# Edge groups of up to four slots, weights in SBUF, two sum banks and an 18-tick plan in a four-layer graph network

## The chip, the cores and the metric

The kernel runs on one core of a Trainium2 chip. The metric is the device time of one execution in microseconds (us), the median of several runs. The engines are TensorE (PE, with its weight loads as PEld), VectorE (DVE), ScalarE (ACT), GpSimd (POOL), and SyncE (SP), which only starts transfers.

## The reference

A graph of 3327 nodes with 256 features passes through four layers. The adjacency matrix is sparse: a node has its own edge and some 8 others. Layers 0, 2 and 3 are transformer layers (8 heads of 32 columns), layer 1 is a graph attention layer whose weights depend on the neighbour's row alone:

```python
qkv = layer_norm(x, g1, be1) @ w_qkv                 # layers 0, 2, 3
scores = einsum('nhd,mhd->hnm', q, k) * SCALE
attn = softmax(where(adj != 0, scores, -inf))
x = x + einsum('hnm,mhd->nhd', attn, v).reshape(n, DIM) @ w_proj + b_proj
x = x + gelu(layer_norm(x, g2, be2) @ w1 + b1) @ w2 + b2
# layer 1
h = x @ Wt.T + bt
w = softmax(where(adj > 0, leaky_relu(h @ Wa.T + ba), NEG))
x = layer_norm(x + (w @ h) @ Wp.T + bp)
```

All of it is in float32.

## The kernel before, in words

**Phases.** The first phase reads the adjacency, finds each node's list of neighbours, sorts the nodes by degree into 26 tiles of 128 places (13 pairs of tiles), and makes q, k and v. Then come `transformer_layer(0)`, `gat_layer`, `transformer_layer(1)` and `transformer_layer(2)` (the reference's layers 0 to 3). Between two of them every engine waits for all others. A branch for a dense graph is there and isn't taken.

**Edge work.** The table `SLOTS` says how many neighbours ("slots") a tile of places has: 4 to 14, once 24, and 231 in all; the node's own edge comes on top. GpSimd fetches one row of keys and values of each place for each slot (`gather`, L1339: one indirect DMA of 128 rows). In layer 0 it also fetches the own row of a tile (L1334); later the own row comes by SyncE (L1003). The rows lie in a ring of 22 entries with two slots each. An entry is a "duo": the own edge alone, or two slots. There are 147 duos in a layer, 110 with two slots and 37 with one. VectorE does for each duo:

- `scores_of` (L1202): query times key, 256 columns for a slot; `sums_of` (L1208): the sums by head;
- `values_of` (L1240): value times softmax weight, in place. The weights are read from the PSUM tile `ps_q`, where ScalarE's exponential puts them (`weigh`, L1137). With two slots, L1249 adds them into one.

TensorE adds the duos of a tile into the one bank `ps_a` by a product with the identity (`gather_up`, L1061), and VectorE divides by the denominator (`normal_out`, L1271, "end" of a tile). The next tile's first product into `ps_a` waits for that.

**The order.** `edge_steps` writes out one list of steps for all engines: for each tile the score steps, with the value steps of the tile before mixed in, then "softmax", and the "end" of tile t-2 at the third place of tile t. A gather is put at the step whose scores lie `AHEAD` (5) duos earlier. After both tiles of a pair have ended, the pair's own work follows over "ticks", ten ticks being the steps up to the next pair's end. The stages of `mlp`, with the engine that matters:

- tick 0 `turn_att` (PE transposes, ACT copies into `attT`, which is the same memory as `h2T`), 1 `project` (PE, L1078), 2 `norm` (DVE adds the residual, L1290, and starts the statistics L237 to L245), 3 `deviation` (POOL, L271 and L273);
- 5 `normalise` (DVE, L262), 6 `turn`, 7 `up0` and `up1`, 9 `up2` and `up3` (PE, L1095; ACT does the gelu), 10 to 14 `down0` to `down3` (PE, L1107; 13 to 15 in layer 1), 15 or 16 `residual` (DVE, L1301). In layer 1 q, k and v of the next layer follow (L313, L338, `scatter` L365 on POOL), in layer 2 the `store` of the output (L1355 on POOL, never ahead of the last gather).

Each engine goes through the steps and ticks in this order, so every engine's queue is strictly in order. DVE's chains of small dependent steps (softmax, statistics, denominators) are kept in `Chains`; `bg.advance` issues the next one behind each larger operation. SyncE starts the loads of layer 2's weights after `landed(sync, 0, 1)`, when the second duo's rows are there.

## Time and profile before

| what | value |
|---|---|
| median of 3 runs | 1978.05 us (1970.67 to 1979.26) |
| the profiled execution | 1971.87 us, span 1970.1 us |
| busy of the span | PE 73%, DVE 70%, POOL 52%, ACT 30% |
| edge layers, from the first gather to the start of the next phase | 272 to 745, 965 to 1494, 1494 to 1970 us |
| granted TensorE clock, mean | 0.858 |

The page lists for each engine how long it computed; issuing a DMA counts as busy on POOL. A busy PE isn't PE at its peak, since a matmul's end is modelled. By the table's third line no engine is busy throughout, and the fourth gives the three places where the change acts: which engine sets the time there has to be read from who waits for whom.

### The profile page before, as it was taken

How to read it: one execution, taken by the hardware profiler on the slowest of the kernel's cores; microseconds unless marked ns; L12 is line 12 of the kernel's file. 1: busy time of each engine (PE TensorE's matmuls, PEld its weight loads, DVE VectorE, ACT ScalarE, POOL GpSimd, SP SyncE). 2: the span in 40 equal slices, each digit the busy share in tenths (PEclk: the TensorE clock that was granted, in tenths of full speed). 3: DMA queues.
4: the chain of work that ended last, by engine and by line, in shares of the span. 5: the costliest groups of instructions: out<-in, count | busy, mean ns of one | idle time of the engine just before them, and what ended most of it. 6: DMA issues, size and time to landing. Idle time of an engine off the chain costs nothing. (4 is left out here: it accounts for less than half of the span.)

```text
span 1970.1 us, 21580 instructions
## 1 busy us (share of the span) xinstructions
PE 1439.9 (73%) x6500; PEld 1066.2 (54%) x6500; DVE 1383.7 (70%) x3649; ACT 599.6 (30%) x1081; POOL 1016.0 (52%) x1167
## 2 busy tenths in 40 slices
PE   4777305988788885879358887889872689688866
PEld 2445102766676675845236665666651367566655
DVE  6888438888988725277398877877613988898860
ACT  4656100432344221124104332343320133143321
POOL 1000456776667444067575666666215565756661
PEclk9899655989898987979759998999995699898978
DMA  9999346666656353024565656665216555855530
GB/s 357 366 369 339 118 124 183 196 186 181 194 162 192 117 184 116 17 97 170 204 224 159 210 171 198 200 186 190 81 54 231 187 177 154 213 180 170 160 111 11
DMA packets 139502, 351.67 MB, mean 179 GB/s; under 512 B 32452, under 2 KB 63432, under 8 KB 136040
## 3 DMA queue, kind: packets, MB, share of 16 engines
q0 software_dynamic: 68336, 224.68, 37.9%
q1 hardware_dynamic: 65816, 121.83, 17.4%
q10 hardware_dynamic: 5216, 3.58, 0.6%
q8 instruction: 59, 0.97, 0.2%
q14 instruction: 75, 0.61, 0.1%
HBM read 286.59 MB, written 63.41 MB: 178 GB/s over the span
## 5 line engine op out<-in xcount | busy, mean ns | idle before, releaser
L1061 PE MATMUL ps_a<-edges_or_adjacency,identity_f 128*128 128x256 f32 x882 | 318.7, 477 | 333.1 <-DVE edges_or_adjacency L1240 236.0
L1339 POOL DMA_INDIRECT edges_or_adjacency<-node_rows,neighbour_rows x462 | 472.9, 1024 | 145.2 <-issue 132.7
L1061 PEld LDWEIGHTS ps_a<-edges_or_adjacency,identity_f 128*128 128x128 f32 x882 | 176.7, 226 | 426.9 <-DVE edges_or_adjacency L1240 252.9
L1202 DVE TENSOR_TENSOR query_times_key<-edges_or_adjacency 128x512 f32<-128x512 f32 (+1 forms) x441 | 270.1, 617 | 88.9 <-DMA edges_or_adjacency<-own_rows_by_place 43.5
L1095 PE MATMUL ps_w<-ff_input_transposed,w_and_w 128*128 128x256 f32 x1248 | 313.8, 409 | 8.4 <-ACT ff_input_transposed L295 8.4
L1107 PE MATMUL ps_o<-w_and_w,ff_hidden 128*128 128x256 f32 x1248 | 290.7, 384 | 0.0
L1095 PEld LDWEIGHTS ps_w<-ff_input_transposed,w_and_w 128*128 128x128 f32 x1248 | 259.0, 210 | 52.4 <-ACT ff_input_transposed L295 11.3
L1339 POOL DMA_INDIRECT edges_or_adjacency<-keys_and_values,neighbours x231 | 236.5, 1024 | 73.5 <-issue 69.9
L1240 DVE TENSOR_TENSOR edges_or_adjacency<-edges_or_adjacency,ps_q 128x512 f32<-128x512 f32 (+1 forms) x441 | 267.5, 607 | 7.3 <-ACT ps_q L1137 6.4
L1208 DVE TENSOR_REDUCE edge_scores<-query_times_key 128x16 f32<-128x512 f32 (+1 forms) x441 | 268.4, 610 | 2.6
L313 PE MATMUL ps_o<-w_qkv,qkv_input_transposed 128*128 128x512 f32 (+1 forms) x624 | 241.7, 525 | 28.9 <-issue 20.5
L1107 PEld LDWEIGHTS ps_o<-w_and_w,ff_hidden 128*128 128x128 f32 x1248 | 235.8, 191 | 40.1 <-issue 9.0
L271 POOL TENSOR_SCALAR reciprocal_deviation<-mean_and_variance 128x2 f32<-128x2 f32 x91 | 24.2, 266 | 392.2 <-DVE mean_and_variance L245 384.5
L313 PEld LDWEIGHTS ps_o<-w_qkv,qkv_input_transposed 128*128 128x128 f32 x624 | 118.4, 202 | 112.2 <-issue 106.2
L1158 ACT ACTIVATE ff_hidden<-ps_w,bias_and_norm_columns 128x256 f32<-128x256 f32 x312 | 128.0, 472 | 151.6 <-PE ps_w L1095 151.2
L1137 ACT ACTIVATE ps_q<-exponents 128x72 f32<-128x72 f32 (+4 forms) x78 | 18.7, 240 | 437.4 <-DVE exponents L1229 437.1
L1249 DVE TENSOR_TENSOR edges_or_adjacency<-edges_or_adjacency 128x256 f32<-128x256 f32 x330 | 139.8, 424 | 9.3
L1290 DVE TENSOR_TENSOR x_nodes<-ps_w,x_nodes 128x512 f32<-128x512 f32 x39 | 27.0, 691 | 119.4 <-PE ps_w L1078 119.4
L294 ACT ACTIVATE ff_input_transposed<-ps_t,bias_and_norm_columns 128x256 f32<-128x256 f32 x39 | 21.9, 562 | 252.8 <-PE ps_t L289 252.8
L541 DVE MAX8 edges_or_adjacency<-ps_q 128x8 f32<-128x256 f32 x171 | 67.6, 423 | 35.8 <-PE ps_q L491 24.4
L365 POOL DMA_INDIRECT node_rows<-kvq_to_store,half_row_of_place x26 | 26.8, 1032 | 123.0 <-ACT kvq_to_store L338 105.7
L334 ACT ACTIVATE kvq_to_store<-ps_o 128x256 f32<-128x256 f32 x78 | 30.0, 384 | 189.7 <-PE ps_o L313 163.9
(174 smaller groups left out, 1915.1 us busy)
## 6 DMA issues: line engine op xcount, KB each, us to landing
edges_or_adjacency<-adj_by_target_tile SPq DMA_DIRECT2D x26, 1664.0 KB, 10.7
own_rows_by_place<-kvq_to_store SPq DMA_DIRECT2D x52, 384.0 KB, 2.3
edges_or_adjacency<-own_rows_by_place SPq DMA_DIRECT2D x52, 384.0 KB, 4.4
adj_transposed<-edges_or_adjacency SPq DMA_DIRECT2D x6, 1664.0 KB, 13.7
node_rows<-kvq_to_store SPq DMA_DIRECT2D x26, 384.0 KB, 7.2
edges_or_adjacency<-node_rows,neighbour_rows POOLq DMA_INDIRECT x462, 3.8
w_and_w<-L_w SPq DMA_DIRECT2D x6, 1024.0 KB, 8.4
edges_or_adjacency<-keys_and_values,neighbours POOLq DMA_INDIRECT x231, 3.7
```

The source lines that it names most:

```text
L313: m = pe.matmul(ps_o[:, c0 // 512, 0:c1 - c0], h1T[:, k, i * P:(i + 1) * P], w_qkv[:, k, c0:c1], start=(k == 0), stop=(k == KD - 1))
L334: act.activation(kv_st[:, i, 2 * D:3 * D], ps_o[:, 0, 0:D], ACT.Copy)
L541: d = dve.max(cand[:, t, 8 * (k + half):8 * (k + half) + 8], fill_banks[f % 4][:, half * SEGMENT:(half + 1) * SEGMENT])
L1061: pe.matmul(ps_a[:, 0:D], identf[:], ring[:, k % RING, 0, D:2 * D], start=(j == 0), stop=(j == duos[t] - 1)).then_inc(S["spread"], 1)
L1095: m = pe.matmul(ps_w[:, c % 2, j * 2 * P:(j + 1) * 2 * P], w_1[:, k, f * P:(f + 1) * P], h2T[:, k, :], start=(k == 0), stop=(k == KD - 1))
L1107: m = pe.matmul(ps_o[:, 1, i * D:(i + 1) * D], ffh[:, f, i * P:(i + 1) * P], w_2[:, f, :], start=False, stop=(i == 1 and f == KF - 1))
L1158: a = act.activation(ffh[:, f, :], src, ACT.Gelu_apprx_tanh, bias=cols[:, cb1 + f:cb1 + f + 1])
L1202: dve.tensor_tensor(prod[:, k % 2, 0:n, :], ring[:, k % RING, 0:n, 0:D], q, ALU.mult).then_inc(S["product"], 1)
L1208: dve.tensor_reduce(score[:, t % 2, first_slot(j) * HEADS:(first_slot(j) + n) * HEADS], prod[:, k % 2, 0:n, :].rearrange("p i (h c) -> p ( ...
L1240: last = dve.tensor_tensor(v, v, w.unsqueeze(3).to_broadcast([P, n, HEADS, HD]), ALU.mult)
L1249: last = dve.tensor_tensor(of[:, 0, :], of[:, 0, :], of[:, 1, :], ALU.add)
L1339: pool.indirect_dma_start(ring[:, k % RING, i, :], None, kv_d[table], bass.IndirectOffsetOnAxis(ap=nbr_kv[table][:, t, c:c + 1], axis=0)). ...
```

## The change

Five things change together in the three transformer layers.

- **Groups.** An edge group holds up to four slots, the own edge among them: 75 groups a layer (54 of four, 7 of three, 6 of two, 8 of one). With three or four slots one addition of one or two slots is made on VectorE, and TensorE then adds the one or two that are left, 142 products a layer for 147. The ring has 44 cells of one slot each; `AHEAD` is 3 groups, and the scores of a tile's first two groups come ahead of the tile before's values. Queries lie ahead of keys and values in a row, so that an own row fills two cells, the second of which is its key and value.
- **Weights in SBUF.** The exponential is written over its input (`expo`), and the value product and the denominator read it there.
- **Two banks.** The tiles' sums go to the two banks of `ps_q` in turn, so a tile's first product waits for the end of the tile before the last one. "end" comes at the fourth place.
- **18 ticks.** `norm` is at tick 4, `deviation` 5, `normalise` 7, `turn` 8, `up0` to `up3` at 9 to 12, `down0` to `down3` at 13 to 16, `residual` at 18, in all three layers. `attT` has memory of its own. `bg.advance` issues two steps at a time in most places.
- **v in a bank of its own** in layer 1 (`ps_a`), and one ScalarE copy for q and k in place of two.

```diff
-RING = 22
-AHEAD = 5
+CELLS = 44
+WIDE = 4
+LANDINGS = 22
+AHEAD = 3
+END_AT = 3
...
+    groups = [-(-(c + 1) // WIDE) for c in slots]
+    first_group = [sum(groups[:t]) for t in range(T)]
+    N_GROUPS = sum(groups)
+
+    def width(t, j):
+        return min(WIDE, slots[t] + 1 - WIDE * j)
+
+
+    cell_of, freed_by, owner, cell = {}, {}, {}, 0
+    for t in range(T):
+        for j in range(groups[t]):
+            size = width(t, j) + (j == 0)
+            cell = 0 if cell + size > CELLS else cell
+            cell_of[t, j] = cell
+            freed_by[t, j] = max([owner.get(c, -1) for c in range(cell, cell + size)])
+            for c in range(cell, cell + size):
+                owner[c] = first_group[t] + j
+            cell += size
...
-                head, rest = scores[:3], scores[3:]
+                scores = [("scores", t, j) for j in range(groups[t])] if t < T else []
+                values = [("values", t - 1, j) for j in range(groups[t - 1])] if t > 0 else []
+                head, rest = scores[:2], scores[2:]
...
-                    mixed.insert(2, ("end", t - 2, 0))
+                    mixed.insert(min(END_AT, len(mixed)), ("end", t - 2, 0))
...
+                if freed_by[t, j] >= 0:
+                    t1 = max(u for u in range(T) if first_group[u] <= freed_by[t, j])
+                    at = max(at, step_of["values", t1, freed_by[t, j] - first_group[t1]])
...
-                prod = sbuf("query_times_key", [P, 2, 2, D], F32, ph)
+                attT = sbuf("attention_transposed", [P, KD, 2 * P], F32, ph)
+                prod = sbuf("query_times_key", [P, 2, WIDE, D], F32, ph)
...
-                first_down, lag = (13, 16) if L == 1 else (10, 15)
-                mlp = [(0, "turn_att"), (1, "project"), (2, "norm"), (3, "deviation"), (5, "normalise"), (6, "turn"), (7, "up0"), (7, "up1"),
-                       (9, "up2"), (9, "up3"), (first_down, "down0"), (lag - 3, "down1"),
-                       (lag - 2, "down2"), (lag - 1, "down3"), (lag, "residual")]
-                after = {0: [(2, "gat_turn"), (3, "gat_tile0"), (5, "gat_tile1")],
+                U0, T0, G0 = L * N_GROUPS, L * T, L * PAIRS
+                lag = 18
+                mlp = [(0, "turn_att"), (1, "project"), (4, "norm"), (5, "deviation"), (7, "normalise"), (8, "turn"), (9, "up0"), (10, "up1"),
+                       (11, "up2"), (12, "up3"), (13, "down0"), (14, "down1"), (15, "down2"), (16, "down3"), (lag, "residual")]
+                after = {0: [(1, "gat_turn"), (2, "gat_tile0"), (3, "gat_tile1")],
                          1: [(0, "qkv_norm"), (1, "qkv_deviation"), (3, "qkv_normalise"), (4, "qkv_turn"), (5, "qk0"), (5, "v0"), (6, "qk1"),
-                             (6, "v1"), (7, "scatter"), (7, "store_own")],
+                             (7, "v1"), (9, "scatter"), (9, "store_own")],
...
                 def landed(engine, t, j):
+                    r = (first_group[t] + j) % LANDINGS
                     if j == 0:
                         own_landed(engine, t)
-                    else:
-                        r = (first_duo[t] + j) % RING
-                        engine.wait_ge(s_ring[r], L * total[r] + landed_count[t, j])
-
-                def own_duo(t):
-                    return ring[:, first_duo[t] % RING, :, :].rearrange("p a c -> p (a c)")
+                    engine.wait_ge(s_ring[r], L * total[r] + landed_count[t, j])
+
+                def own_row(t):
+                    c = cell_of[t, 0]
+                    return ring[:, c:c + 2, :].rearrange("p a c -> p (a c)")
+
+                def cells(t, j):
+
+                    c = cell_of[t, j] + (j == 0)
+                    return ring[:, c:c + width(t, j), :]
 
                 def ring_free(engine, t, j):
-                    k = first_duo[t] + j
-                    if k >= RING:
-                        engine.wait_ge(S["spread"], U0 + k - RING + 1)
+                    k = freed_by[t, j]
+                    if k >= 0:
+                        engine.wait_ge(S["spread"], U0 + k + 1)
...
                     def gather_up(t, j):
-                        k = first_duo[t] + j
+                        k = first_group[t] + j
                         pe.wait_ge(S["spreadable"], U0 + k + 1)
-                        if j == 0 and T0 + t >= 1:
-                            pe.wait_ge(S["a_free"], T0 + t)
-                        pe.matmul(ps_a[:, 0:D], identf[:], ring[:, k % RING, 0, D:2 * D], start=(j == 0),
-                                  stop=(j == duos[t] - 1)).then_inc(S["spread"], 1)
+                        if j == 0 and T0 + t >= 2:
+                            pe.wait_ge(S["a_free"], T0 + t - 1)
+                        n = min(width(t, j), 2)
+                        for i in range(n):
+                            m = pe.matmul(ps_q[:, t % 2, 0:D], identf[:], cells(t, j)[:, i, D:2 * D], start=(j == 0 and i == 0),
+                                          stop=(j == groups[t] - 1 and i == n - 1))
+                        m.then_inc(S["spread"], 1)
...
-                        act.activation(ps_q[:, t % 2, 0:c], expo[:, t % 2, 0:c], ACT.Exp).then_inc(S["weight"], 1)
+                        act.activation(expo[:, t % 2, 0:c], expo[:, t % 2, 0:c], ACT.Exp).then_inc(S["weight"], 1)
...
                     def scores_of(t, j):
-                        k, n = first_duo[t] + j, width(t, j)
+                        k, n = first_group[t] + j, width(t, j)
                         landed(dve, t, j)
                         if U0 + k >= 2:
                             dve.wait_ge(S["score"], U0 + k - 1)
-                        q = own_duo(t)[:, 2 * D:3 * D].unsqueeze(1).to_broadcast([P, n, D])
-                        dve.tensor_tensor(prod[:, k % 2, 0:n, :], ring[:, k % RING, 0:n, 0:D], q, ALU.mult).then_inc(S["product"], 1)
-                        bg.advance()
+                        q = own_row(t)[:, D:2 * D].unsqueeze(1).to_broadcast([P, n, D])
+                        dve.tensor_tensor(prod[:, k % 2, 0:n, :], cells(t, j)[:, :, 0:D], q, ALU.mult).then_inc(S["product"], 1)
+                        bg.advance(2)
...
-                        v = ring[:, k % RING, 0:n, D:2 * D].rearrange("p i (h c) -> p i h c", c=HD)
-                        w = ps_q[:, t % 2, first_slot(j) * HEADS:(first_slot(j) + n) * HEADS].rearrange("p (i h) -> p i h", h=HEADS)
+                        of = cells(t, j)[:, :, D:2 * D]
+                        v = of.rearrange("p i (h c) -> p i h c", c=HD)
+                        w = expo[:, t % 2, WIDE * j * HEADS:(WIDE * j + n) * HEADS].rearrange("p (i h) -> p i h", h=HEADS)
                         last = dve.tensor_tensor(v, v, w.unsqueeze(3).to_broadcast([P, n, HEADS, HD]), ALU.mult)
                         if j == 0:
                             chain_of["sum", t] = bg.start(denominator(t))
-                        if n == 2:
+                        if n > 2:
                             last.then_inc(vec.sem, vec.one())
                             m = vec.n
                             bg.advance()
                             dve.wait_ge(vec.sem, m)
-                            of = ring[:, k % RING, :, D:2 * D]
-                            last = dve.tensor_tensor(of[:, 0, :], of[:, 0, :], of[:, 1, :], ALU.add)
+                            last = dve.tensor_tensor(of[:, 0:n - 2, :], of[:, 0:n - 2, :], of[:, 2:n, :], ALU.add)
                         last.then_inc(S["spreadable"], 1)
-                        bg.advance()
+                        bg.advance(2)
...
                     def gather(t, j):
-                        k = first_duo[t] + j
-                        if j == 0 and L > 0:
-                            return
                         ring_free(pool, t, j)
-                        if j == 0:
+                        if j == 0 and L == 0:
                             if t >= 4:
-                                pool.wait_ge(S["product"], U0 + first_duo[t - 4] + 1)
-                            pool.indirect_dma_start(own_duo(t), None, rows_d, bass.IndirectOffsetOnAxis(
+                                pool.wait_ge(S["product"], U0 + first_group[t - 4] + 1)
+                            pool.indirect_dma_start(own_row(t), None, rows_d, bass.IndirectOffsetOnAxis(
                                 ap=ids[:, t:t + 1], axis=0)).then_inc(S[f"own_landed_{t % 4}"], 16)
-                            return
-                        for i in range(width(t, j)):
-                            c = 2 * (j - 1) + i
-                            pool.indirect_dma_start(ring[:, k % RING, i, :], None, kv_d[table], bass.IndirectOffsetOnAxis(
-                                ap=nbr_kv[table][:, t, c:c + 1], axis=0)).then_inc(s_ring[k % RING], 16)
+                        for i in range(j == 0, width(t, j)):
+                            c = WIDE * j + i - 1
+                            pool.indirect_dma_start(cells(t, j)[:, i, :], None, kv_d[table], bass.IndirectOffsetOnAxis(
+                                ap=nbr_kv[table][:, t, c:c + 1], axis=0)).then_inc(s_ring[(first_group[t] + j) % LANDINGS], 16)
```

The listings below are of layer 2 (its last pairs), in program order, and without times.

VectorE, from the end of a pair's statistics (L244, L245), before: the pair's `normalise` (L262) comes nine rows behind the last one shown.

```order
L244 BN_AGGR mean_and_variance<-norm_statistics 128x2 [waits vector_steps,rstd_0]
L245 BN_AGGR mean_and_variance<-norm_statistics 128x2
L1202 TENSOR_TENSOR query_times_key<-edges_or_adjacency 128x512 [waits score,edges_landed_2]
L1240 TENSOR_TENSOR edges_or_adjacency<-edges_or_adjacency,ps_q 128x256
L1208 TENSOR_REDUCE edge_scores<-query_times_key 128x16 [waits product]
L1202 TENSOR_TENSOR query_times_key<-edges_or_adjacency 128x256 [waits score,edges_landed_3]
L1208 TENSOR_REDUCE edge_scores<-query_times_key 128x8 [waits product]
L1202 TENSOR_TENSOR query_times_key<-edges_or_adjacency 128x256 [waits score,own_loaded_0]
```

The same place now: L264 and L265 are the statistics' end, L282 and L283 `normalise`, L1270 the value product (now with `exponents` as an input), L1278 the addition.

```order
L1258 TENSOR_TENSOR exponents<-exponents,largest_scores 128x48 [waits vector_steps]
L1278 TENSOR_TENSOR edges_or_adjacency<-edges_or_adjacency 128x2x256 [waits vector_steps]
L264 BN_AGGR mean_and_variance<-norm_statistics 128x2 [waits vector_steps,rstd_0]
L265 BN_AGGR mean_and_variance<-norm_statistics 128x2
L1270 TENSOR_TENSOR edges_or_adjacency<-edges_or_adjacency,exponents 128x256
L282 TENSOR_SCALAR normalised<-x_nodes,mean_and_variance,reciprocal_deviation 128x256 [waits t_full,rstd_0]
L283 TENSOR_SCALAR normalised<-x_nodes,mean_and_variance,reciprocal_deviation 128x256
L1231 TENSOR_TENSOR query_times_key<-edges_or_adjacency 128x1024 [waits score,edges_landed_21,own_loaded_3]
```

Between the two places there were 14 rows, and there is now one. 

TensorE around a pair's `turn_att` (the transposes of `attention_pair`) and `project` (L1078), before; L1095 is `up2` and `up3` of the pair before it, L1107 a `down`:

```order
L1095 MATMUL ps_w<-ff_input_transposed,w_and_w 128x256 [waits w0_free]
L1095 MATMUL ps_w<-ff_input_transposed,w_and_w 128x256 x3
L1095 MATMUL ps_w<-ff_input_transposed,w_and_w 128x256 [waits w1_free]
L1095 MATMUL ps_w<-ff_input_transposed,w_and_w 128x256 x3
L1105 MATMUL ps_o<-bias_rows_in_three_parts,three_rows_of_ones 128x512 [waits o1_free,w1_free]
L1107 MATMUL ps_o<-w_and_w,ff_hidden 128x256 x4
L289 MATMUL ps_t<-identity_f,attention_pair 128x128 [waits t_free,att]
L289 MATMUL ps_t<-identity_f,attention_pair 128x128 x3
L1061 MATMUL ps_a<-edges_or_adjacency,identity_f 128x256 [waits a_free,spreadable]
L1075 MATMUL ps_w<-bias_rows_in_three_parts,three_rows_of_ones 128x512 [waits w0_free,bias_moved,t_free,w_main]
L1078 MATMUL ps_w<-w_proj,ff_input_transposed 128x256 x4
L1107 MATMUL ps_o<-w_and_w,ff_hidden 128x256 [waits w1_free]
```

And now (L1123 `up`, L1106 `project`, L1088 the sums of edge groups):

```order
L1123 MATMUL ps_w<-ff_input_transposed,w_and_w 128x256 [waits w0_free,t_free]
L1123 MATMUL ps_w<-ff_input_transposed,w_and_w 128x256 x3
L1123 MATMUL ps_w<-ff_input_transposed,w_and_w 128x256 [waits w1_free]
L1123 MATMUL ps_w<-ff_input_transposed,w_and_w 128x256 x3
L309 MATMUL ps_t<-identity_f,attention_pair 128x128 [waits t_free,att]
L309 MATMUL ps_t<-identity_f,attention_pair 128x128 x3
L1088 MATMUL ps_q<-edges_or_adjacency,identity_f 128x256 [waits spreadable]
L1123 MATMUL ps_w<-ff_input_transposed,w_and_w 128x256 [waits w0_free]
L1123 MATMUL ps_w<-ff_input_transposed,w_and_w 128x256 x3
L1103 MATMUL ps_w<-bias_rows_in_three_parts,three_rows_of_ones 128x512 [waits w0_free,bias_moved,t_free,w_main]
L1106 MATMUL ps_w<-w_proj,attention_transposed 128x256 x4
L1123 MATMUL ps_w<-ff_input_transposed,w_and_w 128x256 [waits w1_free]
```

The transposes and `project` stood behind `up2`, `up3` and `down0` of the pair before; now `turn_att` stands ahead of `up2`, and `project` ahead of `up3`.

## Rows read from the trace of the kernel before

**Rows 1.** Windows, edge stretches: us; busy PE, PEld, DVE, ACT, POOL; clock; DMA share.

```profile
315.80:702.20 386.40, 318.29 (x1342) 249.93 (x1343) 317.42 (x748) 132.27 (x247) 240.60 (x249) 0.88 0.57 168
1009.20:1426.40 417.20, 353.59 (x1414) 265.91 (x1415) 333.68 (x814) 144.91 (x272) 247.44 (x264) 0.93 0.57 176
1544.90:1923.20 378.30, 304.07 (x1214) 235.59 (x1215) 317.30 (x748) 115.04 (x192) 235.04 (x238) 0.88 0.55 163
```

**Rows 2.** Waits in the stretch of layer 0: who, for what, us, times, longest.

```profile
DVE x_nodes L1290 <- PE ps_w L1078: 23.9, 11, 3.9
DVE attention_pair L1271 <- PE ps_a L1061: 22.4, 10, 5.1
```

**Rows 3.** Waits in the stretch of layer 1: who, for what, us, times, longest.

```profile
DVE x_nodes L1290 <- PE ps_w L1078: 45.0, 12, 5.8
...
DVE attention_pair L1271 <- PE ps_a L1061: 15.1, 10, 4.5
...
DVE x_nodes L1301 <- PE ps_o L1107: 10.5, 9, 2.6
```

**Rows 4.** Waits in the stretch of layer 2: who, for what, us, times, longest.

```profile
DVE x_nodes L1290 <- PE ps_w L1078: 23.4, 11, 3.5
...
DVE attention_pair L1271 <- PE ps_a L1061: 16.2, 10, 4.4
```

**Rows 5.** Timeline of POOL, end of layer 2: last gather, first, last store.

```profile
1880.90 0.95 POOL L1339 DMA_INDIRECT edges_or_adjacency<-node_rows,neighbour_rows  x1 [0.30 <-issue]
1882.15 1.54 POOL L1355 DMA_INDIRECT out<-x_nodes,node_of_place  x1 [0.30 <-issue]
...
1907.87 0.98 POOL L1355 DMA_INDIRECT out<-x_nodes,node_of_place  x1 [0.31 <-issue]
```

**Rows 6.** Timeline of VectorE after these stores.

```profile
1909.96 0.41 DVE L262 TENSOR_SCALAR normalised<-x_nodes,mean_and_variance,reciprocal_deviation 128x256 f32<-128x256 f32 x1 [10.26 <-POOL reciprocal_deviation L273]
```

**Rows 7.** Timeline of VectorE, start of layer 2.

```profile
1517.43 0.43 DVE L1188 CAST bias_first_part<-bias_rows 128x512 bf16<-128x512 f32 x1 [6.06 <-DMA w_and_w<-L_w]
```

**Rows 8.** Timeline of VectorE, layer 2: start us, us, line, operation, tiles.

```profile
1564.55 0.69 DVE L1202 TENSOR_TENSOR query_times_key<-edges_or_adjacency 128x512 f32<-128x512 f32 x1
1565.16 0.68 DVE L1240 TENSOR_TENSOR edges_or_adjacency<-edges_or_adjacency,ps_q 128x512 f32<-128x512 f32 x1
1565.87 0.42 DVE L1249 TENSOR_TENSOR edges_or_adjacency<-edges_or_adjacency 128x256 f32<-128x256 f32 x1
1566.21 0.68 DVE L1208 TENSOR_REDUCE edge_scores<-query_times_key 128x16 f32<-128x512 f32 x1
...
1568.19 0.68 DVE L1202 TENSOR_TENSOR query_times_key<-edges_or_adjacency 128x512 f32<-128x512 f32 x1
```

**Rows 9.** Gathers by their line: ns min/median/max.

```profile
L1339 POOL DMA_INDIRECT edges_or_adjacency<-node_rows,neighbour_rows x462: 942/947/1482, 272.3 to 1880.9; - x154
```

**Rows 10.** Gathers in the page: count, busy us, mean ns, idle before them.

```profile
L1339 POOL DMA_INDIRECT edges_or_adjacency<-node_rows,neighbour_rows x462 | 472.9, 1024 | 145.2 <-issue 132.7
```

**Rows 11.** Timeline of two gathers, layer 2.

```profile
1566.81 0.68 DVE L1240 TENSOR_TENSOR edges_or_adjacency<-edges_or_adjacency,ps_q 128x512 f32<-128x512 f32 x1
...
1567.01 0.94 POOL L1339 DMA_INDIRECT edges_or_adjacency<-node_rows,neighbour_rows  x1 [0.30 <-issue]
...
1568.26 1.44 POOL L1339 DMA_INDIRECT edges_or_adjacency<-node_rows,neighbour_rows  x1 [0.30 <-issue]
```

**Rows 12.** Timeline of a gather behind two score products, layer 1.

```profile
1355.02 1.29 DVE L1202 TENSOR_TENSOR query_times_key<-edges_or_adjacency 128x512 f32<-128x512 f32 x2
1355.12 1.41 POOL L1339 DMA_INDIRECT edges_or_adjacency<-keys_and_values,neighbours  x1 [0.30 <-issue]
```

**Rows 13.** Score products by their line: ns min/median/max.

```profile
L1202 DVE TENSOR_TENSOR query_times_key<-edges_or_adjacency x441: 389/684/764, 275.5 to 1895.7; 128x512 f32<-128x512 f32 x114, 128x256 f32<-128x256 f32 x33
```

**Rows 14.** Timeline of POOL: the last gather of layer 0.

```profile
667.27 0.95 POOL L1339 DMA_INDIRECT edges_or_adjacency<-node_rows,neighbour_rows  x1 [0.30 <-issue]
```

**Rows 15.** Chain that ended last, TensorE in layer 2: start us, us, what.

```profile
1572.80 3.45 PE ps_w L1095 x16
```

119 lines of the change are left out of this document (56 added, 63 removed).

## The prediction

> **What bounds the kernel now.** I read the windows of the three edge stretches first (a stretch runs from the first to the last clearing of `attention_pair`), then who waits for whom in each, then single places in the timeline. The windows [rows 1] show three different balances: TensorE is busy 318 of 386 us in layer 0 and 304 of 378 in layer 2, but 354 of 417 in layer 1, that is 29.5 us for each of 12 pairs where layer 2 has some 25; VectorE is busy 317 to 334 everywhere. The reader is to see that VectorE has 55 to 80 us a stretch in which it does nothing, and the waits say for what [rows 2 to 4]: for the product of `project` (L1290: 23.9, 45.0, 23.4 us), since it stands on TensorE behind `up2`, `up3` and `down0` of the pair before, and for `ps_a` at the end of a tile (L1271: 22.4, 15.1, 16.2), in layer 1 also for `down` (L1301: 10.5). Two waits lie outside this pattern: at the end of layer 2 a pair's `normalise` waited 10.3 us for POOL, which was issuing 20 output stores from 1882 to 1909 [rows 5, 6], and in front of layer 2 VectorE waited 6.1 us for the weights [rows 7]. So VectorE with its waits sets layers 0 and 2, TensorE layer 1. The granted clock, 0.88 and 0.93, was higher where TensorE was busier, and I cost no change of it.
>
> **The change, part by part.** All sums are against the profiled execution, 1971.9 us; the median shown is 0.3% above it, and a measurement can tell a change of some 0.5%.
>
> *VectorE's groups.* A product of 512 columns takes 0.61 from start to start, an addition of 256 takes 0.34 [rows 8]: 0.275 for 256 columns and 0.06 for an instruction. From a value product to its own addition 0.71 pass, 0.10 to 0.11 more than the product needs. Groups: 147 to 75, with three instructions each, and 110 to 61 additions, so 265 fewer instructions a layer: −16 us. 49 fewer dependent pairs by 0.11: −5.4. The additions now hold 115 times 256 columns (54 double, 7 single) and not 110: +1.3. That is −20 a layer, 18.5 of it in the stretch.
>
> *TensorE's waits.* `turn_att` and `project` stand ahead of `up2` and `up3` now (the second pair of listings), and `norm` comes three ticks behind `project` and not one; two ticks are 5 to 6 us of a 30 us pair, more than the largest such wait in layer 2, 3.5 us. With two banks a tile's first product doesn't wait for the end before, and "end" comes one place later. I leave 6 us of the two waits in each stretch: in layer 2 39.6 become 6, −33.6. The other moved stages issue the same instructions, and behind them nobody waited for long; TensorE's products go from 147 to 142, no change. The merged ScalarE copy, the bank for v, the weights written to SBUF and the new layout of a row cost nothing: ScalarE is busy a third of the stretch [rows 1] and no wait of VectorE on it is among the large ones. If that cover were gone, it would be some 0.3 us a tile, 8 us a layer.
>
> *POOL's stores.* With fewer gathers left behind the last pairs' deviations (three ahead of the 20 stores, where 14 were), the deviation is no longer so far behind: 10.3 becomes 3, −7.3.
>
> *A new wait: `normalise`.* Between a pair's statistics and `normalise` VectorE had 14 rows of work and has one now (the first pair of listings), while POOL must still find the deviation, behind at most one gather of 0.95 [rows 9]. `normalise` heads VectorE's queue, and the next score products stand behind it. The trace shows no such wait but the one of [rows 6]; its bounds are nothing (POOL just idle) and 1.5 us (a full gather and the two small steps). I take 1.0 a pair, since POOL is issuing most of the time: +12.
>
> *DMA.* VectorE will run closer behind the gathers: +5, between nothing and twice that. The weights of layer 2 are requested when the second group has landed, 7 gathers and not 2: five by 1.25 later, and VectorE's wait for them [rows 7] grows by as much: +6.3.
>
> *Gathers.* This is the term that I trust least. A gather takes 0.947 by the median [rows 9] and 1.024 in the mean [rows 10], and 0.30 more to be issued, so one in 1.25 at best, and 1.32. What lengthens it stands in [rows 8, 11]: the gather at 1568.26 began 0.07 behind a score product (two inputs in SBUF) and took 1.44; the one at 1567.01 began within a value product, whose weights come from PSUM, and took 0.94. So a gather waits out a VectorE instruction with both inputs in SBUF. Behind two such products in a row it took 1.41 [rows 12], so it gets in between them. In the changed kernel the value product has both inputs in SBUF too, and 54 groups of four make products of 1.22 us (4 × 0.275 + 0.06, and a record is some 0.07 longer than its spacing). With random starts the mean wait is, for 370 us, (54 × (2 × 0.57 + 0.14) + some 6 for the small groups) / 370 = 0.20, where 0.57 is (1.22 − 0.15)²/2, 0.14 the same for the addition, and 0.15 what a gather seems to do before it minds. The same sum for before gives 0.054 where the trace has 0.077, so by 1.4: 0.28, an interval of 1.53. But starts aren't random: a gather that waited ends about 1.2 behind the product's end, and VectorE has in between other work; if one of three gathers waits, 3 take 4.09, or 1.36. Between 1.25 and 1.53 I take 1.40.
> The Trainium skill (SBUF — State Buffer, "Who interferes with whom") has the rule: a VectorE instruction with two SBUF inputs contends with a GpSimd instruction that reads SBUF, one with a single such input doesn't, and whoever is first holds the shared ports for the whole instruction. The first half is what these rows show. By the last part a score product that begins within a gather would wait up to 0.95, and this trace disagrees: the longest of 441 took 0.764, and the median 0.684 [rows 13].
>
> *The sum.* Layer 2, VectorE sets: −18.5 − 33.6 − 7.3 + 12 + 5 + 6.3 = −36. Layer 0: the same sum without the last and the stores would be −47, but POOL needs 257 gathers × 1.40 + 16 for the deviations = 376 where now 396 pass from the first gather at 272 to the last [rows 14], so −20; and the last gather is then 22 us ahead of the stretch's end and not 35, as the ring no longer runs full: −33. Layer 1, TensorE sets: 11 pairs of 29.5 + 1.4 that I leave for waits, and the pair with the tile of 24 at POOL's rate, 28 gathers by 1.4, another three or four by the same and 2 of deviations, 44: 384 for 417, −33. Around them: a pair's `up1` to `up3`, 24 instructions or 5.2 us of TensorE (16 take 3.45 [rows 15]), fall behind the last end, +4 in all; the first group of each layer waits for three gathers where it waited for one or two, +6. Together −36 − 33 − 33 + 10 = −92: **1880 us**.
>
> **The rivals.**
> - **POOL sets all of it** at 1.53 a gather. Layer 0: 257 × 1.53 + 16 = 409, and 13 less behind it: no gain. Layer 1: −29, layer 2: 231 × 1.53 + 16 + 6 = 375 against 388, and 20 less behind the last gather, −33. With +10: −52, **1920**. For it: the random-start sum. Against it: [rows 12] and the phase.
> - **TensorE's waits come back** at another place (`residual` for `down3`, `norm` behind a later `up`), since one engine's queue has the same work in another order. Then the 46, 71 and 40 us stay, and what is left is VectorE's −20 a layer, +12 for `normalise`, +10: about **1965**, no change. For it: layer 1 has TensorE busy 85% already. Against it: two ticks and a bank are a real distance.
> - **A value product waits for the gather in flight.** No product before has this pair of inputs and such a length. The chance that it begins within a gather is 0.95/1.40, the mean wait 0.48: 0.33 × 75 = +24 a layer, less where others set: about **1930**. This is the last part of the skill's rule above, which would bring this time. Against it: [rows 13].
> - **Slower: a gather doesn't get in between a value product and its addition**, where VectorE is idle for 0.11 only. The closed run is then 1.22 + 0.68 = 1.90. The mean wait is (54 × 1.90²/2 + 54 × 1.22²/2 + small ones) / 370 = 0.40, by 1.3: 0.52, an interval of 1.77. Layer 0: 257 × 1.77 + 16 = 471 against 396, less 13: +62. Layer 1 425 against 427: 0. Layer 2: 425 against 388, less 20: +17. With +10: **2060**. It makes the kernel slower from an interval of 1.65 on. Against it: in [rows 12] the gather got in between two products that left no gap at all.
>
> **How the numbers follow.** Forecast 0.60 (its own range, from interval 1.33 to 1.47 and the unknown 6, 12 and 5 us: 1845 to 1915); POOL's rate 0.18; waits come back 0.09; product waits 0.07; slower 0.06. That leaves 0.86 for faster, 0.07 for the same and 0.07 for slower. The range of 1842 to 1935 leaves out the third and the last rival and some of the edges.
>
> **What would show it.** Products L1231 and L1270 of four slots at 1.2 us; gathers at 1.10 to 1.2 in the mean, those of 2 us if the slower rival holds; stretches of some 350, 384 and 342 us; the waits for `project` and for the sums below 6 us in each; `normalise` (L282) waiting about 1 us for POOL per pair; VectorE waiting 12 us for weights ahead of layer 2. Gathers whose spacing is 1.5 with an idle VectorE would prove the first rival, a large wait for `down` or `project` the second, value products with a spread up to 2 us the third. I am wrong if the three stretches together fall by less than 60 us or more than 140.

## The result and the profile after

| | before | changed |
|---|---|---|
| median, us | 1978.05 (1970.67 to 1979.26) | 1952.03 (1947.87 to 1952.91) |
| ratio, 95% interval | 1 | 0.990 (0.987 to 0.993) |
| profiled execution and its span, us | 1971.87, 1970.1 | 1952.91, 1951.2 |
| stretches of layers 0, 1, 2, us | 386.4, 417.2, 378.3 | 379.4, 397.7, 353.6 |
| first gather to the stretch's start ("head"), us | 43.5, 44.1, 51.3 | 55.4, 52.4, 60.6 |

The kernel is 1.0% faster; I had forecast 4.7%. The stretches gave 51 us where 106 were forecast, which is under the 60 us that the prediction named as its sign of being wrong, and the heads took back 29.5 where 12 were. The windows of the changed kernel, first the three stretches, then the three heads (columns as in [rows 1]):

```profile
330.00:709.40 379.40, 298.96 (x1300) 242.88 (x1299) 292.55 (x498) 127.94 (x239) 259.11 (x241) 0.90 0.57 165
1017.80:1415.50 397.70, 333.83 (x1380) 258.62 (x1379) 308.11 (x558) 141.09 (x246) 263.14 (x258) 0.94 0.60 182
1547.80:1901.40 353.60, 282.78 (x1180) 227.27 (x1179) 292.23 (x499) 111.65 (x186) 248.48 (x232) 0.92 0.58 170
274.60:330.00 55.40, 11.86 (x24) 7.23 (x24) 36.12 (x57) 1.81 (x6) 43.20 (x41) 0.50 0.74 222
965.40:1017.80 52.40, 11.85 (x24) 7.22 (x24) 35.97 (x57) 0.79 (x3) 41.13 (x38) 0.50 0.77 240
1487.20:1547.80 60.60, 11.84 (x24) 7.23 (x24) 35.68 (x57) 1.60 (x4) 47.20 (x45) 0.56 0.81 268
```

and the heads of the kernel before:

```profile
272.30:315.80 43.50, 11.88 (x20) 5.01 (x20) 32.70 (x71) 1.79 (x6) 33.75 (x33) 0.50 0.76 232
965.10:1009.20 44.10, 11.88 (x20) 5.01 (x20) 32.63 (x72) 0.70 (x3) 34.04 (x34) 0.50 0.82 264
1493.60:1544.90 51.30, 11.88 (x20) 5.00 (x20) 32.59 (x71) 1.99 (x4) 38.72 (x39) 0.50 0.86 294
```

VectorE does 25 us less in each stretch, which is more than the 18.5 forecast, but in layer 0 the stretch is only 7 us shorter: VectorE's idle time rose from 69 us to 87 there, from 84 to 90 in layer 1, and stayed at 61 in layer 2. In a head VectorE works 3 us more and waits 5 to 9 us more, because 38 to 45 operations of POOL pass before the first pair ends, and 33 to 39 before. That these operations set the head is tested by e9 below. The waits of the changed kernel in the stretch of layer 0 answer to [rows 2]:

```profile
DVE x_nodes L1319 <- PE ps_w L1106: 27.3, 9, 6.1
DVE normalised L282 <- POOL reciprocal_deviation L293: 21.5, 12, 7.6
DVE query_times_key L1231 <- DMA edges_or_adjacency<-node_rows,neighbour_rows: 19.3, 10, 5.9
...
DVE edges_or_adjacency L1270 <- ACT exponents L1165: 10.7, 1, 10.7
```

in layer 1 to [rows 3]:

```profile
DVE x_nodes L1330 <- PE ps_o L1135: 30.2, 9, 5.2
DVE normalised L282 <- POOL reciprocal_deviation L293: 23.2, 16, 3.2
DVE x_nodes L1319 <- PE ps_w L1106: 10.6, 7, 2.6
```

and in layer 2 to [rows 4]:

```profile
DVE x_nodes L1319 <- PE ps_w L1106: 19.5, 9, 3.9
...
DVE normalised L282 <- POOL reciprocal_deviation L293: 15.1, 12, 3.5
DVE query_times_key L1231 <- DMA edges_or_adjacency<-node_rows,neighbour_rows: 12.6, 6, 7.1
...
DVE edges_or_adjacency L1270 <- ACT exponents L1165: 7.4, 1, 7.4
```

The wait for sums (L1300 now) is gone from the lists, to 1.0 us in the whole program. The wait for `project` (L1319) isn't in layers 0 and 2: 27.3 and 19.5 for 23.9 and 23.4. In layer 1 it fell from 45.0 to 10.6, but the wait for `down` (L1330) grew from 10.5 to 30.2. New are the wait for POOL's deviation (L282), for rows (L1231), and one for the exponential (L1270), once in each layer. That one is at the last tile. ScalarE (ACT) in layer 2:

```profile
1883.56 0.84 ACT L1187 ACTIVATE ff_hidden<-ps_w,bias_and_norm_columns 128x256 f32<-128x256 f32 x2 [4.32 <-PE ps_w L1123]
1884.42 1.28 ACT L1165 ACT_TABLE_LOAD   x1
1885.71 0.30 ACT L1165 ACTIVATE exponents<-exponents 128x120 f32<-128x120 f32 x1
```

and VectorE, whose last step before the exponential is L1258:

```profile
1878.40 0.28 DVE L1258 TENSOR_TENSOR exponents<-exponents,largest_scores 128x120 f32<-128x120 f32 x1
1886.05 1.23 DVE L1270 TENSOR_TENSOR edges_or_adjacency<-edges_or_adjacency,exponents 128x1024 f32<-128x1024 f32 x1 [7.37 <-ACT exponents L1165]
```

VectorE had the exponents ready at 1878.7, but the exponential stands on ScalarE behind the gelu of `up3` of an earlier pair, which TensorE delivered at 1883.5. Gathers and products by their lines (min/median/max, as in [rows 9, 13]):

```profile
L1364 POOL DMA_INDIRECT edges_or_adjacency<-node_rows,neighbour_rows x462: 940/947/2223, 274.6 to 1867.5; - x154
L1364 POOL DMA_INDIRECT edges_or_adjacency<-keys_and_values,neighbours x231: 942/948/2164, 965.4 to 1377.8; - x116
```

```profile
L1270 DVE TENSOR_TENSOR edges_or_adjacency<-edges_or_adjacency,exponents x225: 390/1215/1267, 299.8 to 1898.0; 128x1024 f32<-128x1024 f32 x78, 128x256 f32<-128x256 f32 x14, 128x768 f32<-128x768 f32 x11, 128x512 f32<-128x512 f32 x10
```

The gathers' mean rose from 1.024 [rows 10] to 1.126 and 1.103 in the page's groups, with 0.30 between two: one in 1.42, where I took 1.40. The value product took 1.267 at most beside a median of 1.215, and the 133 of 225 that began while a gather was running took 1.255 at most, so it isn't held by a gather, as little as the score product in [rows 13]. The last place is the tile of 24 in layer 2, where the pair takes 48.3 us and took 43.3:

```profile
1691.62 1.23 DVE L1231 TENSOR_TENSOR query_times_key<-edges_or_adjacency 128x1024 f32<-128x1024 f32 x1 [2.01 <-DMA edges_or_adjacency<-node_rows,neighbour_rows]
1699.91 1.23 DVE L1231 TENSOR_TENSOR query_times_key<-edges_or_adjacency 128x1024 f32<-128x1024 f32 x1 [7.07 <-DMA edges_or_adjacency<-node_rows,neighbour_rows]
```

```profile
1715.58 0.94 POOL L1364 DMA_INDIRECT edges_or_adjacency<-node_rows,neighbour_rows  x1 [7.42 <-PE ps_q L1088]
```

First VectorE waits for rows, 2.0 and 7.1 us, then POOL waits 7.4 for a free place in the ring.

### The profile page after: what moved, and what is told of

Read it like the earlier page. It is cut to its first block and busy times, and to the rows that moved or that the text cites. A ratio compares the mean times of both kernels' runs of the same rounds, so it can differ in the third digit from the quotient of the medians.

```text
span 1951.2 us, 20332 instructions
## 1 busy us (share of the span) xinstructions
PE 1395.9 (72%) x6470; PEld 1067.3 (55%) x6470; DVE 1320.3 (68%) x2855; ACT 596.3 (31%) x1003; POOL 1091.1 (56%) x1167
## 5 line engine op out<-in xcount | busy, mean ns | idle before, releaser
L1364 POOL DMA_INDIRECT edges_or_adjacency<-node_rows,neighbour_rows x462 | 520.1, 1126 | 160.3 <-issue 145.4
L1088 PE MATMUL ps_q<-edges_or_adjacency,identity_f 128*128 128x256 f32 x852 | 271.7, 452 | 364.7 <-DVE edges_or_adjacency L1278 348.1
L1088 PEld LDWEIGHTS ps_q<-edges_or_adjacency,identity_f 128*128 128x128 f32 x852 | 179.9, 222 | 422.0 <-DVE edges_or_adjacency L1278 379.5
L1123 PE MATMUL ps_w<-ff_input_transposed,w_and_w 128*128 128x256 f32 x1248 | 327.4, 412 | 9.5 <-ACT ff_input_transposed L315 9.5
L1231 DVE TENSOR_TENSOR query_times_key<-edges_or_adjacency 128x1024 f32<-128x1024 f32 (+3 forms) x225 | 238.0, 1066 | 133.8 <-DMA edges_or_adjacency<-node_rows,neighbour_rows 89.9
L1123 PEld LDWEIGHTS ps_w<-ff_input_transposed,w_and_w 128*128 128x128 f32 x1248 | 257.3, 211 | 50.5 <-ACT ff_input_transposed L315 11.9
L1270 DVE TENSOR_TENSOR edges_or_adjacency<-edges_or_adjacency,exponents 128x1024 f32<-128x1024 f32 (+3 forms) x225 | 238.3, 1059 | 28.4 <-ACT exponents L1165 28.1
L337 PE MATMUL ps_o<-w_qkv,qkv_input_transposed 128*128 128x512 f32 (+1 forms) x520 | 220.8, 558 | 26.4 <-issue 18.5
L1237 DVE TENSOR_REDUCE edge_scores<-query_times_key 128x32 f32<-128x1024 f32 (+3 forms) x225 | 234.0, 1052 | 1.4
L1278 DVE TENSOR_TENSOR edges_or_adjacency<-edges_or_adjacency 128x512 f32<-128x512 f32 (+1 forms) x183 | 120.0, 656 | 1.7
L1165 ACT ACTIVATE exponents<-exponents 128x72 f32<-128x72 f32 (+4 forms) x78 | 21.0, 269 | 283.5 <-DVE exponents L1258 283.1
L1330 DVE TENSOR_TENSOR x_nodes<-ps_o,x_nodes 128x512 f32<-128x512 f32 x39 | 26.8, 686 | 103.5 <-PE ps_o L1135 103.5
L358 ACT ACTIVATE kvq_to_store<-ps_o 128x512 f32<-128x512 f32 x78 | 46.5, 597 | 154.5 <-PE ps_o L337 130.5
L1319 DVE TENSOR_TENSOR x_nodes<-ps_w,x_nodes 128x512 f32<-128x512 f32 x39 | 26.7, 686 | 89.1 <-PE ps_w L1106 89.1
```

What stands on the lines that cost most here:

```text
L337: m = pe.matmul(into[:, 0:c1 - c0], h1T[:, k, i * P:(i + 1) * P], w_qkv[:, k, c0:c1], start=(k == 0), stop=(k == KD - 1))
L358: act.activation(kv_st[:, i, 0:2 * D], ps_o[:, 0, 0:2 * D], ACT.Copy).then_inc(S["o0_free"], 1)
L1088: m = pe.matmul(ps_q[:, t % 2, 0:D], identf[:], cells(t, j)[:, i, D:2 * D], start=(j == 0 and i == 0), stop=(j == groups[t] - 1 and i == n ...
L1123: m = pe.matmul(ps_w[:, c % 2, j * 2 * P:(j + 1) * 2 * P], w_1[:, k, f * P:(f + 1) * P], h2T[:, k, :], start=(k == 0), stop=(k == KD - 1))
L1231: dve.tensor_tensor(prod[:, k % 2, 0:n, :], cells(t, j)[:, :, 0:D], q, ALU.mult).then_inc(S["product"], 1)
L1237: dve.tensor_reduce(score[:, t % 2, WIDE * j * HEADS:(WIDE * j + n) * HEADS], prod[:, k % 2, 0:n, :].rearrange("p i (h c) -> p (i h) c", c ...
```

## The experiments

Ratios are to the kernel before on the same chip, with their 95% intervals. Stretches are those of the profiled execution; two profiles of the changed kernel differ by up to 3 us in one. The profile of e5 is of its slowest execution, 13 us above the median.

| run | median | ratio | stretches | heads |
|---|---|---|---|---|
| e0 changed kernel again | 1954.9 | 0.990 (0.986 to 0.993) | 382, 398, 356 | 56, 53, 61 |
| e13 before, 18 ticks in layers 0 and 2 | 1896.0 | 0.962 (0.960 to 0.964) | 352, 413, 349 | 44, 44, 51 |
| e2 changed, old ticks | 2031.1 | 1.028 (1.025 to 1.032) | 397, 424, 393 | 57, 52, 61 |
| e14 changed, groups of two | 1883.3 | 0.956 (0.954 to 0.958) | 355, 390, 348 | 45, 46, 53 |
| e16 as e14, end at the fourth place | 1913.5 | 0.970 (0.966 to 0.973) | 369, 397, 347 | 48, 48, 58 |
| e15 as e14, two waits shortened | 1880.7 | 0.954 (0.952 to 0.956) | 354, 387, 348 | 46, 46, 52 |
| f2 groups of three | 2015.4 | 1.021 (1.018 to 1.024) | 414, 427, 379 | 51, 48, 57 |
| e9 three gathers of four | 1910.2 | 0.967 (0.964 to 0.971) | 371, 392, 351 | 45, 45, 58 |
| e10 no additions | 1915.4 | 0.972 (0.970 to 0.974) | 368, 389, 341 | 55, 52, 58 |
| e3 all sums on TensorE | 1952.1 | 0.988 (0.985 to 0.991) | 380, 409, 352 | 54, 52, 58 |
| e1 layer 2's weights in PSUM | 1954.6 | 0.993 (0.990 to 0.995) | 379, 398, 352 | 56, 53, 60 |
| e12 exponential and load ahead | 1945.3 | 0.987 (0.985 to 0.989) | 373, 399, 355 | 56, 52, 55 |
| e5 end at the third place | 1984.0 | 1.006 (1.004 to 1.008) | 399, 419, 367 | 55, 52, 59 |
| e7 four groups ahead | 1980.3 | 1.004 (1.002 to 1.007) | 386, 397, 377 | 56, 53, 60 |
| f1 values in halves | 1970.2 | 0.999 (0.996 to 1.002) | 387, 403, 360 | 55, 53, 61 |
| f3 norm a tick later | 1943.4 | 0.984 (0.981 to 0.988) | 380, 401, 348 | 56, 51, 60 |
| f4 ups packed | 1963.3 | 0.996 (0.994 to 0.998) | 382, 394, 365 | 55, 52, 61 |
| f5 ups packed, norm later | 1970.6 | 0.999 (0.998 to 1.001) | 387, 398, 367 | 56, 53, 62 |

**The plan alone: e13 and e2.** e0, the changed kernel as it is, was the mark:

> The changed kernel once more, as the mark for the runs beside it. The first measurement gave 0.990 of the kernel before. I expect 0.987 to 0.993, and the three stretches at 379, 398 and 354 us within 2 us each.

e13 is the kernel before with these lines (and `after` of layer 0 and the two waits of ScalarE on `attT` and `h2T` as in the change):

```diff
-        attT = h2T
+                attT = sbuf("attention_transposed", [P, KD, 2 * P], F32, ph)
+                if L != 1:
+                    lag = 18
+                    mlp = [(0, "turn_att"), (1, "project"), (4, "norm"), (5, "deviation"), ...
```

> The kernel before with one part of the change: the stages of layers 0 and 2 at the 18 ticks, and attT in memory of its own. Duos, weights in PSUM, one bank for the sums; layer 1 as before. Theory A (the plan alone carries the gain, the groups carry none): the waits for project (23.9 and 23.4 us) fall below 8 and each of the two stretches is 12 to 20 us shorter, in all 25 to 40 us faster than before. Theory B (plan and groups need each other: with duos the old plan was good, with groups it isn't): under 8 us of gain. The wait for sums (22.4 and 16.2) should stay, and the last pair may get a wait for the exponential of 7 to 11.

e2 has `mlp`, `lag` and `after` of before in the changed kernel:

```diff
-                lag = 18
+                first_down, lag = (13, 16) if L == 1 else (10, 15)
```

> Groups, weights in SBUF and two banks as changed, but the stages at the ticks of the kernel before (project right behind up2 and up3, norm one tick behind project, down and residual earlier). Theory A, the order of the stages sets layers 0 and 2: VectorE's waits for project go from 27, 11 and 20 us back to 24 to 45 a stretch and each stretch is 10 us longer, in all 25 to 40 us slower than the changed kernel. Theory B, the groups themselves (POOL's longer gathers, and VectorE that waits for four of them) are the limit: within 8 us of the changed kernel. In both, the 7 to 11 us that the last tile's value product waits for the exponential should shrink, as up2 and up3 are no longer ahead of it on ScalarE.

The plan by itself, with `attT` in memory of its own, is worth 76 us in two layers, three to four times what the whole change gave (26 us in the first measurement, 19 in e0) and about twice what I expected of it. In the e13 stretch of layer 0 the waits are these:

```profile
DVE normalised L261 <- POOL reciprocal_deviation L272: 10.2, 2, 10.0
...
DVE query_times_key L1207 <- DMA edges_or_adjacency<-node_rows,neighbour_rows: 5.7, 6, 2.1
```

Neither `project` nor the sums are among the waits above 3 us any more (the 22.4 and 16.2 us for the sums went without a second bank, which I hadn't expected: so the second bank isn't needed for that). Layer 1, which kept its plan, stands at 413 for 417. In e2 the old plan with the groups is worse than the kernel before, by the wait that the expectation names, only larger:

```profile
DVE x_nodes L1320 <- PE ps_w L1107: 75.6, 11, 8.4
```

The plan gives 76 us by e13, in two layers, and its removal costs 76 us by e2, in three, so that the two figures are equal is in part chance. e2 has all of the change but the plan's ticks, and stands at 2031 us where the kernel before had 1974: all else in the change, which is mostly the groups, costs 57 us. Theory A was right of the plan, and neither theory had the rest.

**The width of the groups: e14, e16, e15, f2.**

```diff
-WIDE = 4
-AHEAD = 3
-END_AT = 3
+WIDE = 2
+AHEAD = 5
+END_AT = 2
...
-                head, rest = scores[:2], scores[2:]
+                head, rest = scores[:3], scores[3:]
...
-                        n = min(width(t, j), 2)
+                        n = 1
...
-                        if n > 2:
+                        if n > 1:
...
-                            last = dve.tensor_tensor(of[:, 0:n - 2, :], of[:, 0:n - 2, :], of[:, 2:n, :], ALU.add)
+                            last = dve.tensor_tensor(of[:, 0, :], of[:, 0, :], of[:, 1, :], ALU.add)
```

> The changed kernel with groups of at most two slots (the own edge among them): the score products of a tile's first three groups ahead, end at the third place, gathers five groups ahead, and one addition in each group of two, so that TensorE adds one row for a group. Everything else as changed: weights in SBUF, two banks, 18 ticks in all three layers, the bank for v. Theory the width of the groups is what takes back the plan's gain (the kernel before with 18 ticks in two layers had 0.962): heads of 44, 44 and 51 us, waits for project under 8 us a stretch, stretches of some 355, 390 and 350, ratio 0.945 to 0.965. Theory the weights in SBUF (longer gathers) take it: gathers keep a mean of 1.10 and more, and the ratio stays at 0.975 to 0.99.

The windows of the e14 stretches, and its wait for `project` in layer 0:

```profile
316.10:670.80 354.70, 290.20 (x1298) 227.35 (x1299) 321.78 (x725) 105.22 (x223) 246.89 (x248) 0.94 0.63 182
971.90:1361.40 389.50, 333.28 (x1376) 250.09 (x1377) 338.50 (x790) 119.70 (x230) 266.15 (x264) 0.95 0.62 189
1485.30:1832.80 347.50, 285.16 (x1174) 218.89 (x1175) 320.84 (x725) 90.54 (x170) 240.13 (x238) 0.93 0.60 177
```

```profile
DVE x_nodes L1319 <- PE ps_w L1106: 3.8, 6, 1.7
```

VectorE is busy 29 to 30 us more in each stretch than in the changed kernel, and each stretch is 6 to 25 us shorter; the heads are 7 to 10 us shorter too. With groups of two 70 us come. The first theory holds in its numbers, and the weights in SBUF aren't what takes the gain. But e14 changes the end's place, the lead and the scores ahead along with the width, and in layer 1 it has a wait of its own, 21 us for the exponential.

e16 moves END_AT back to 3 and AHEAD to 6; e15 has the two edits of e12 on e14; f2 has WIDE = 3 and AHEAD = 4 in the changed kernel.

> Groups of two as in e14, but a tile's end at the fourth place and gathers six groups ahead. If place and lead matter little with groups of two: 1875 to 1890 us. The wait of layer 1's last tile for the exponential (21 us in e14) may change with the shifted ticks; heads 1 us longer.

> Groups of two as in e14, with the last tile's exponential ahead of the last up3 on ScalarE and layer 2's weights requested after the first group. The first edit gave 5 us in layer 0 and none in the others, the second 6 in layer 2. Here I expect 3 to 8 us less than e14; if the groups of two have no such wait for the exponential, only the load's part, 0 to 3 us.

> The changed kernel with groups of up to three slots (94 groups a layer), gathers four groups ahead. If the harm grows with the width: between e14 and the changed kernel, 1905 to 1935 us, heads of 49 to 51 us in layers 0 and 1, waits for project 8 to 20 us a stretch. If groups of four alone meet a bad rounding of the ticks: near e14, 1885 to 1895.

The end at the fourth place and the longer lead cost 30 us with groups of two, so my expectation missed there. Against the changed kernel, which has the end at the same place, e16 is about 40 us faster (0.970 for 0.990): so much of the 70 goes with the width, and the other 30 with the place and the lead. With groups of four the third place isn't better but slower (e5). e15 is the fastest version of all, by 3 us over e14. And groups of three aren't between two and four but far slower. Their wait in layer 0 is a different one:

```profile
DVE edges_or_adjacency L1270 <- ACT exponents L1165: 62.7, 11, 11.0
```

The value product waits for the exponential once a pair, since the exponential falls behind the gelu of `up3` on ScalarE. Neither branch of that expectation held. So the cost isn't one of width alone: it depends on where a group's steps put each stage.

**What sets the time: e9, e10, e3.** e9 leaves the fourth gather of a group out, so that this slot is computed from old rows; e10 leaves the additions out, so that the third and fourth slot are missing; e3 leaves them out too, but adds all slots on TensorE. The lines of e9, of e10 and e3, and of e3 alone:

```diff
-                        for i in range(j == 0, width(t, j)):
+                        for i in range(j == 0, min(width(t, j), 3)):
...
-                        if n > 2:
+                        if False:
...
-                        n = min(width(t, j), 2)
+                        n = width(t, j)
```

> Leaves out the fourth gather of each group of four (54 a layer), so VectorE works there on rows that were in the ring before; all else is the same. It takes 54 x 1.42 = 77 us from POOL in each layer. Theory POOL sets: each edge layer 30 to 60 us shorter, until VectorE and TensorE set it at some 345, 375 and 335 us a stretch. Theory VectorE and TensorE set in ordinary pairs, POOL only at the tile of 24 and at a layer's start: 5 to 8 us less in that pair, 5 to 8 less ahead of each stretch, and ordinary pairs within 0.5 us of the changed kernel: 30 to 50 us in all.

> Leaves out VectorE's additions, 61 a layer; TensorE adds two slots of a group as changed, so the third and fourth slots are missing from the sums. VectorE has 38 us a layer less and nothing is added elsewhere. Theory VectorE's work sets the ordinary pairs: 2 to 2.5 us less a pair, each stretch 20 to 30 us shorter than the changed kernel, 60 to 85 in all. Theory the pairs run in lockstep with TensorE's queue and POOL: the time goes to waits for project, down and the deviation, under 8 us a stretch. The run with all sums on TensorE had -2, +11 and +1 us.

> No additions on VectorE; TensorE adds all slots of a group: 257 products a layer, not 142. VectorE loses 54 x 0.66 + 7 x 0.34 = 38 us a layer, TensorE gains 115 x 0.216 = 25 us. If VectorE with POOL sets layers 0 and 2 and TensorE layer 1: -15 to -25 us in layers 0 and 2 each, +10 to +25 in layer 1, in all 10 to 35 us faster than the changed kernel. If the queues' order sets the pairs, TensorE's waits grow by what VectorE saves and the sum is within 8 us or slower. Gathers have one kind of two-input instruction less beside them: mean from 1.12 to about 1.09.

e9: 54 gathers fewer a layer, 77 us of POOL's time, moved ordinary pairs of layers 1 and 2 by under 1.5 us each (all but one), but the pair with the tile of 24 by 4 to 6, the first pair of layer 0 by 5, and the heads by 10, 8 and 3. In the stretch of layer 0 the wait for rows fell from 19 to 6 us and the one for `project` grew from 27 to 39. So POOL is the limit in the heads, in that first pair and at that tile, and the second theory is the nearer one, with the 45 us of its range. e10 took 32 us of work from VectorE in a stretch and gave 12, 9 and 12; the windows of layers 0 and 2:

```profile
329.00:696.70 367.70, 292.66 (x1299) 238.29 (x1299) 260.81 (x442) 128.05 (x239) 262.32 (x241) 0.91 0.59 171
...
1524.50:1865.80 341.30, 274.73 (x1179) 221.34 (x1179) 260.17 (x442) 111.54 (x185) 261.77 (x236) 0.94 0.60 178
```

A third comes through, between the two theories; the rest went to waits (for the deviation 40 us for 21 in layer 0, for rows 33 for 19). e3 gives the same to VectorE and 25 us to TensorE, and stands where the changed kernel does, with layer 1 11 us longer as expected. The gain forecast for layers 0 and 2 didn't come. So neither POOL nor VectorE sets an ordinary pair by itself. No run takes work from TensorE, so that it does isn't excluded.

**The granted clock.** The prediction costs no change of it. The windows show a mean of 0.90, 0.94 and 0.92 in the stretches of the changed kernel, 0.88, 0.93 and 0.88 before, 0.94, 0.95 and 0.93 in e14, and in layer 0 of e13, f4 (below) and e3:

```profile
316.20:668.40 352.20, 291.81 (x1320) 232.40 (x1321) 318.36 (x748) 104.50 (x223) 239.77 (x248) 0.93 0.62 184
329.40:711.50 382.10, 300.61 (x1300) 244.00 (x1299) 292.43 (x498) 104.83 (x221) 257.12 (x241) 0.87 0.56 164
327.40:707.60 380.20, 329.23 (x1513) 273.77 (x1512) 261.29 (x442) 127.92 (x239) 261.96 (x241) 0.95 0.57 165
```

TensorE's busy time in that stretch was 318 us before and is 292 in e13, with 22 products fewer (some 5 us by [rows 15]). So a part of what the plan gives comes with the higher clock, and the groups of four get less of it. Whether the clock follows the waits or feeds them isn't shown, since no run holds it still. e3 speaks against the clock as the whole cause: it had 0.95, 0.97 and 0.97, and still waited 23, 10 and 21 us for `project`, though with 25 us more of TensorE's work.

**The gathers and the long operations: e1, f1, e7.** e1 puts layer 2's weights in the PSUM banks that are free there; f1 splits a group's value product and addition in halves of two slots; e7 has AHEAD = 4.

```diff
+                def weights_of(t):
+                    return expo[:, t % 2, :] if L < 2 else (ps_a[:], ps_o[:, 0, :])[t % 2]
...
+                        for a in range(0, n, 2):
+                            h = min(2, n - a)
```

> The changed kernel with layer 2's weights in PSUM, in the two banks that are free in that layer; layers 0 and 1 as changed. The mean gather of layer 2 should fall from 1.135 to 1.04 to 1.08 (score products and additions still have two inputs in SBUF), 13 to 22 us of POOL's time. Theory POOL's lengthened gathers cost time in the pairs: the stretch of layer 2 gets 8 to 15 us shorter. Theory they cost only where VectorE waits for rows (the tile of 24 and the head): 2 to 6 us in both together, and ordinary pairs are within 0.5 us.

> The changed kernel, but a group's value product and addition in halves of two slots; steps, groups, gathers and TensorE's products as they are. VectorE gets about 61 products and 60 additions more a layer (+15 us: 121 x 0.06, 60 x 0.11, and some columns). Theory the long operations do the harm (a gather that waits 1.2 to 1.9 us, a queue that is held): gathers' mean falls from 1.12 to 1.05 to 1.09 and the stretches stay equal or fall in spite of the +15. Theory coarse steps and whole groups do it: stretches 5 to 15 us longer each.

> The changed kernel with gathers four groups ahead and not three. Theory the lead of the gathers is too short for groups of four: VectorE's waits for rows (19, 9 and 13 us) halve and the pair of the tile of 24 falls by 2 to 4 us, 10 to 20 us in all. Theory POOL's rate and the 44 cells set it: heads and that pair stay, since both are bound by the number of rows; within 6 us of the changed kernel, and a later statistics step waits longer for POOL.

e1: the mean gather of layer 2 fell from 1.135 to 1.105 only, and the stretch by 1.5 to 4 us, which is about what two profiles differ by. f1: stretches 5 to 8 us longer for about 12 more of VectorE's work; halves didn't help, so the harm isn't in the length of VectorE's value product and addition. Of the gathers f1 says little, as their mean hardly fell (1.105, 1.084 and 1.134 for 1.118, 1.103 and 1.133). e7: the pair of the tile of 24 fell to 45, 45 and 43 us, from 50, 49 and 48, so its cost was the short lead; and the waits for rows fell to 9, 5 and 4. But the wait for the deviation grew by 9 to 23 us, and in all it is 1.4% slower. In layer 2 a single wait of 25.2 us, in a pair of 51 us, makes most of that: POOL issues 18 stores in a row, from 1871 to 1894, ahead of the deviation:

```profile
1870.91 1.04 POOL L1380 DMA_INDIRECT out<-x_nodes,node_of_place  x1 [0.30 <-issue]
...
1892.93 0.99 POOL L1380 DMA_INDIRECT out<-x_nodes,node_of_place  x1 [0.30 <-issue]
1893.93 0.27 POOL L291 TENSOR_SCALAR reciprocal_deviation<-mean_and_variance 128x2 f32<-128x2 f32 x1
```

Each theory of that run saw a half. What four groups of lead would give with the stores elsewhere wasn't run.

**Single waits: e12, e5, f3, f4, f5.** e12 puts the last tile's `weigh` ahead of the last `up3` before it on ScalarE and uses `landed(sync, 0, 0)` for the weights of layer 2; e5 has END_AT = 2; f3 has `norm` and `deviation` at 5 and 6; f4 has `up0` and `up1` at 9, `up2` at 10, `up3` at 11; f5 has both.

> Two edits on the changed kernel: ScalarE does the last tile's exponential ahead of the gelu of the last up3 before it, and layer 2's weights are requested when the first group has landed and not the second. If these two waits are on the path: the last tile's 10.7, 10.0 and 7.4 us fall to under 3 each, and the weights' 13.7 us to about 9: 20 to 30 us faster than the changed kernel. If the last pair is bound by TensorE anyway: the last pair of a layer is as long as now (28 to 31 us) and only the load's 4 to 5 us come.

> Only the place of a tile's end: the third in the next tile but one, as before, and not the fourth. Theory the longer head (55, 52, 61 us from the first gather to the first pair's end, 12, 8 and 9 more than before) comes from the place of the end: each head 3 to 6 us shorter. Theory it comes from POOL, since more rows must be in: also shorter, as one group fewer stands ahead; if less than 1.5 us, the place has no part in it. In the stretches VectorE should wait for the sums (L1300), which it does for 2 us now: 1 us a pair, 10 to 15 us in each stretch. In all within 15 us of the changed kernel, rather slower.

> The changed kernel with norm and deviation one tick later (5 and 6); normalise stays at 7. Theory the wait for project is only a matter of the tick: 27, 11 and 20 us fall by more than half, some 1.4 us a pair, but the deviation then stands closer to normalise, and that wait grows; 10 to 20 us faster in all if the first counts more. Theory TensorE's queue is late as a whole, since each sum in it waits for a whole group's values: the wait moves to normalise, down or the deviation, and the time is within 8 us.

> The changed kernel with up0 and up1 at tick 9, up2 at 10 and up3 at 11, so that no exponential stands between them; all else as changed. Table loads of ScalarE: from 40 a stretch to about 23. Theory the exponential between the ups is what a coarse grid costs: waits for project 27, 11 and 20 us fall by half or more and the kernel is 20 to 45 us faster than the changed one. Theory the coarse groups cost through rows and TensorE's sums as well: 0 to 15 us faster, with new waits for the exponential (L1270) behind up3, as with groups of three (63, 55 and 53 us there; then it would be slower).

> f4 with norm and deviation a tick later as in f3 (which gave 10 us). If both act on the same wait: within 8 us of the better of f3 and f4. If they add: 30 to 50 us faster than the changed kernel. Groups of two gave 1883; if this comes near 1900, the groups of four were laid badly on the ticks, and not bad in themselves.

e12: the load gave 6 us in the head of layer 2, and the exponential some 5 in layer 0 alone, though its wait fell to 5.5, 8.6 and 2.2; of the 20 to 30 us of the first theory 10 came. e5: heads 0.7 to 2 us shorter, but the wait for `project` grew to 39, 27 and 33 us and the one for the exponential to some 20 a layer; 1.6% slower than the changed kernel, where I expected 15 us at most. f3 takes the wait for `project` away in all three layers, and most of what it gave went on to others, in layer 0:

```profile
DVE normalised L282 <- POOL reciprocal_deviation L293: 32.4, 12, 9.2
DVE edges_or_adjacency L1270 <- ACT exponents L1165: 28.2, 9, 10.4
```

They were 21.5 and 10.7 before the edit; the stretch stayed at 380, and about 10 us came in all, 6 of them in the stretch of layer 2, with an interval that touches that of the changed kernel's. f4 was meant to settle why: the changed kernel loads ScalarE's tables 40 times in a stretch, since an exponential falls between the `up` stages, and e13 and e14 do 22 or 23 times where their plan is the new one. f4 does it 22 times too, and is slower by 0.6%, with the wait for `project` at 33 and 29 us in layers 0 and 2, where both theories had it faster. The clock fell as well, to 0.87 and 0.89 in these two stretches. So taking the 18 loads out doesn't bring the time back. f5 shows no sum of gains either: it is slower than f3 and f4 and stands at the time before.

## Why the prediction was wrong

- **VectorE's work** (18.5 us less a stretch): 25 less. Right in sign, a third larger.
- **TensorE's waits** ("I leave 6 us of the two waits in each stretch"): this is the step that failed. The two waits are 28, 11 and 20 us, not 6, and in layer 1, where 1.4 us a pair were left for waits, VectorE waits another 30 us for `down`. e13 shows that the plan does remove both when the edge work is in duos. Nor would the forecast have come by mending this term alone: f3 takes the wait for `project` away, and 10 us come, as other waits grow. That waits can be struck one by one from a sum is what the prediction had wrong. I had judged the distance between `project` and `norm` in ticks of a pair's time; but ticks fall on steps, and a pair away from the tile of 24 now has 12 to 17 steps (20 to 33 before), of up to 2 us each. Which stage lands behind which then changes with the width (f2), the end's place (e5, e16) and a single tick (f3).
- **Gathers** (one in 1.40): 1.42 measured. Right, with some luck: the 4.09 us for three gathers don't come out of the rows (three at 1.25 and a wait of half a product of 1.22 are 4.3), and 1.40 was picked between two bounds. And I let POOL set layer 0 by it as a sum over the layer. 399 us passed from its first to its last gather and not 376, because POOL was held for 25 us, 10.6 of them for the statistics and 6.9 for the ring; and the last gather is 35 us ahead of the stretch's end, as before, and not 22. By e9 POOL's rate decides only in the heads, in layer 0's first pair and at the tile of 24. (The VectorE sum beside it, −47, is −42 by its own terms; it set nothing.)
- **Heads** (+6 for the first group in all three, +6.3 for the weights): +12, +8 and +9. Only the first group was priced, but each of the first tiles' groups has to wait for all its rows, and more rows must be in before the first pair ends (e9: 10, 8 and 3 us shorter with fewer gathers). The weights' part was right: VectorE waited 13.7 us, 12.4 were forecast.
- **The tile of 24** (44 us in layer 1): 49.4, and 5 to 7 more than before in layers 0 and 2, by the lead of three groups (e7).
- **The last tile's exponential**, 10.7, 10.0 and 7.4 us, was in no term.
- **The deviation** (+12): 21.5 for 5.7 in layer 0 and 15.1 for 10.3 in layer 2, which is the right size; in layer 1 23.2, where no term had it. The stores' 10.3 became 3.5, as forecast.
- **The clock** (no change): it rose by 0.01 to 0.04, in the forecast's favour.
- **The rivals.** The nearest was the second, TensorE's waits come back (0.09, about 1965): it named the wait of `residual` for `down3`, which came back in layer 1, but it kept all of the waits where about half went, and its reason was the same work in another order on TensorE and not the size of the steps. The third, a value product that waits for the gather in flight, didn't show. Nor did the fourth, that a gather doesn't get in between a value product and its addition: 34 gathers began during a value product, over 0.15 us before the addition that followed it directly, and all of them waited for the product alone: they ended 0.82 us behind it, two of them 0.94. Gathers of 2.2 us stand at two score products in a row. That a VectorE instruction with two SBUF inputs contends with a GpSimd instruction that reads SBUF, which the Trainium skill states (SBUF — State Buffer, "Who interferes with whom"), is borne out once more, by gathers 0.1 us longer in the mean. That issue order decides who blocks, which is stated there too, isn't, by the 1.267 above: here only the gather waits.

Open is why `project`, in layer 1 `down`, and the deviation come late with groups of four: the stretches are 25, 8 and 6 us longer than those of e14, though VectorE has some 30 us less to do in each. That the place of a stage among the coarser steps does it is argued, not shown. Splitting VectorE's operations (f1) and taking the table loads out (f4) didn't bring the time back, moving `norm` (f3) mostly moved the wait, and the part of the clock wasn't separated.

## What to carry to other kernels

Where stages are laid on a grid of steps, a change of the step's size is a change of the order on every queue: the listings have to be read for the new size before a wait is called gone. Parts of a change should be priced apart; here one part gave 76 us and the rest took 57 of them, and the smaller groups that cost VectorE 30 us more a stretch won. And a batch that waits for all its inputs costs at the start of a pipeline, where nothing hides it: 7 to 10 us a layer here, for groups of four against groups of two.

## What the runs showed of the hardware

A gather that begins just before the end of the first of two score products in a row waits for both. In layer 2 of the changed kernel:

```profile
1676.85 2.35 DVE L1231 TENSOR_TENSOR query_times_key<-edges_or_adjacency 128x1024 f32<-128x1024 f32 x2
```

```profile
1677.86 2.18 POOL L1364 DMA_INDIRECT edges_or_adjacency<-node_rows,neighbour_rows  x1 [0.30 <-issue]
```

The first product ends about 1678.0, 0.2 us into the gather, which takes 2.18: 1.23 above its median, to the end of the second product at 1679.2. In [rows 12] a gather that began 0.6 before the end of the first got in between. All 14 gathers of over 2.1 us began 0.11 to 0.15 us before the second of two such products, and none of the 9 that began 0.2 us or more before a second product, of scores or values, waited for it. So the early part of a gather, some 0.15 us, doesn't mind, and if the first product ends in it, the next one comes first.
